# An attention output stage: merged loads, x loaded early, denominators laid out by a 0/1 product, and the projection as three f32r products

## The diff under test

The attention stage stores its two halves with the half as the outer dimension of `scratch_att`, and `x1` now lies in the memory of `v_tok`; x is loaded into it during the last turn of the attention stage, in four parts of 2 MB. The output stage loads each half of a chunk with one DMA of 1 MB, from a ring of three buffers. The reciprocals of the denominators stay in SBUF, are split into a high part rounded to f32r and the rest, and are laid out over the 32 partitions of each head by a product with a 0/1 matrix made from the identity. The weights and the quotients are split in the same manner, and the projection is high x high + low x high + high x low. The loops of the stage are unrolled.

Below, in `stage_output`, the removed lines are not shown (they stand above), nor are the semaphores' declarations.

```diff
-        self.att = nc.dram_tensor("scratch_att", (HEADS, 2, HD, N), F32, kind="Internal").ap()
+        self.att = nc.dram_tensor("scratch_att", (2, HEADS, HD, N), F32, kind="Internal").ap()
...
-                    sp.dma_start(scr.att[head, :, :, at:at + BANK],
+                    sp.dma_start(scr.att[:, head, :, at:at + BANK],
...
+            def load_x(part):
+                sp.wait_ge(v_in, done(HEADS))
+                at = slice(part * UNIT, (part + 1) * UNIT)
+                sp.dma_start(x1[:, :, at], x.rearrange("(k p) n -> p k n", p=P)[:, :, at]).then_inc(x_in, 16)
...
+                    if final and 2 <= place < 6:
+                        load_x(place - 2)
...
+def stage_output(nc, x1, x_in, chan_o, woT, ident_d, scr):
     R2 = 0.5 ** 0.5
+    RING = 3
+    WIDE = N // 2
     with ExitStack() as ctx:
         def sb(name, shape, dt=F32):
             return ctx.enter_context(nc.sbuf_tensor(name, shape, dt))
+        def pb(name):
+            return ctx.enter_context(nc.psum_tensor(name, [P, BANK], F32))
         def sem(name):
             return ctx.enter_context(nc.semaphore(name))
         w = sb("c_w", [P, KC, C])
+        w_hi = sb("c_w_hi", [P, KC, C], F32R)
+        w_lo = sb("c_w_lo", [P, KC, C], F32R)
         bo = sb("c_bo", [P, KC])
         bor = sb("c_bor", [P, KC])
+        ident = sb("c_ident", [P, P])
+        att = sb("c_att", [P, RING, KC, BANK])
+        odd = sb("c_odd", [P, RING, KC, BANK])
+        att_hi = sb("c_att_hi", [P, 2, KC, BANK], F32R)
+        att_lo = sb("c_att_lo", [P, 2, KC, BANK], F32R)
+        dens = sb("c_dens", [P, 2, BANK])
+        inv = sb("c_inv", [P, BANK])
+        inv_hi = sb("c_inv_hi", [P, BANK], F32R)
+        inv_lo = sb("c_inv_lo", [P, BANK], F32R)
+        sel = sb("c_sel", [P, CHUNKS, HEADS, HD], F32R)
+        pinv = [pb(f"c_pinv{k}") for k in range(KC)]
+        pout = [pb(f"c_pout{t}") for t in range(KC)]
...
         @block.sync
         def _(sp):
             for s in range(2):
+                sp.dma_start(dens[:, s, :], scr.att_den[:, s, :].rearrange("h (a n) -> h a n", n=BANK)).then_inc(den_in, 16)
+            sp.dma_start(ident[:], ident_d).then_inc(ident_in, 16)
+            for n in range(CHUNKS):
+                r, at = n % RING, slice(n * BANK, (n + 1) * BANK)
+                if n >= RING:
+                    sp.wait_ge(att_low, n - RING + 1)
+                for s, dst in ((0, att), (1, odd)):
+                    sp.dma_start(dst[:, r, :, :], scr.att[s].rearrange("(k h) d n -> (h d) k n", k=KC)[
+                        :, :, at]).then_inc(att_in[r], 16)
+                if n == 0:
+                    sp.dma_start(w[:], woT.rearrange("(k p) o -> p k o", p=P)).then_inc(w_in, 16)
+                    sp.dma_start(bo[:], chan_o).then_inc(w_in, 16)
         @block.tensor
         def _(pe):
+            def lay_out(n):
+                pe.wait_ge(selected, n + 1)
+                for k in range(KC):
+                    if n:
+                        pe.wait_ge(divided, (n - 1) * KC + k + 1)
+                    lhs = sel[:, n, 4 * k:4 * (k + 1), :]
+                    pe.matmul(pinv[k][:], lhs, inv_hi[:], start=True, stop=False)
+                    pe.matmul(pinv[k][:], lhs, inv_lo[:], start=False, stop=True).then_inc(spread, 1)
+            pe.wait_ge(inv_ready, 1)
+            lay_out(0)
+            pe.wait_ge(w_split, 1)
+            for n in range(CHUNKS):
+                if n + 1 < CHUNKS:
+                    lay_out(n + 1)
+                for t in range(KC):
+                    if n:
+                        pe.wait_ge(added, (n - 1) * KC + t + 1)
+                    if t == 0:
+                        pe.wait_ge(att_high, n + 1)
+                    for k in range(KC):
+                        for lhs in (w_hi, w_lo):
+                            pe.matmul(pout[t][:], lhs[:, k, t * P:(t + 1) * P], att_hi[:, n % 2, k, :],
+                                      start=(k == 0 and lhs is w_hi), stop=False)
+                    if t == 0:
+                        pe.wait_ge(att_low, n + 1)
+                    for k in range(KC):
+                        mm = pe.matmul(pout[t][:], w_hi[:, k, t * P:(t + 1) * P], att_lo[:, n % 2, k, :],
+                                       start=False, stop=(k == KC - 1))
+                    mm.then_inc(mm_done, 1)
         @block.scalar
         def _(act):
+            act.wait_ge(ident_in, 16)
+            rows = ident[:].rearrange("p (h n) -> p n h", n=CHUNKS)
+            for n in range(CHUNKS):
+                act.activation(sel[:, n, :, :], rows[:, n, :].unsqueeze(2).to_broadcast([P, HEADS, HD]),
+                               ACT.Copy).then_inc(selected, 1)
             act.wait_ge(w_in, 32)
+            act.activation(w_hi[:], w[:], ACT.Copy).then_inc(w_high, 1)
+            act.mul(bor[:], bo[:], R2).then_inc(bor_ready, 1)
+            act.wait_ge(bor_ready, 1)
+            act.wait_ge(x_in, 16 * 4)
+            def scale(half):
                 for k in range(KC):
+                    at = x1[:, k, half * WIDE:(half + 1) * WIDE]
                     act.activation(at, at, ACT.Identity, bias=bor[:, k:k + 1], scale=R2).then_inc(scaled, 1)
+            scale(0)
+            for n in range(CHUNKS):
+                act.wait_ge(divided, (n + 1) * KC)
+                if n >= 2:
+                    act.wait_ge(mm_done, (n - 1) * KC)
+                act.activation(att_hi[:, n % 2, :, :], att[:, n % RING, :, :], ACT.Copy).then_inc(att_high, 1)
+                if n == 1:
+                    scale(1)
         @block.vector
         def _(dve):
+            def quotients(n):
+                r = n % RING
+                dve.wait_ge(att_in[r], (n // RING + 1) * 32)
+                dve.tensor_tensor(att[:, r, :, :], att[:, r, :, :], odd[:, r, :, :], ALU.add).then_inc(joined, 1)
+                dve.wait_ge(joined, n + 1)
+                for k in range(KC):
+                    dve.wait_ge(spread, n * KC + k + 1)
+                    dve.tensor_tensor(att[:, r, k, :], att[:, r, k, :], pinv[k][:], ALU.mult).then_inc(divided, 1)
+            def low(n):
+                dve.wait_ge(att_high, n + 1)
+                if n >= 2:
+                    dve.wait_ge(mm_done, (n - 1) * KC)
+                dve.tensor_tensor(att_lo[:, n % 2, :, :], att[:, n % RING, :, :], att_hi[:, n % 2, :, :].bitcast(F32),
+                                  ALU.subtract).then_inc(att_low, 1)
             dve.wait_ge(den_in, 32)
+            dve.tensor_tensor(dens[:, 0, :], dens[:, 0, :], dens[:, 1, :], ALU.add).then_inc(chain, 1)
+            dve.wait_ge(chain, 1)
+            dve.reciprocal(inv[:], dens[:, 0, :]).then_inc(chain, 1)
+            dve.wait_ge(chain, 2)
+            dve.tensor_copy(inv_hi[:], inv[:]).then_inc(chain, 1)
+            dve.wait_ge(chain, 3)
+            dve.tensor_tensor(inv_lo[:], inv[:], inv_hi[:].bitcast(F32), ALU.subtract).then_inc(inv_ready, 1)
+            quotients(0)
+            dve.wait_ge(w_high, 1)
+            dve.tensor_tensor(w_lo[:], w[:], w_hi[:].bitcast(F32), ALU.subtract).then_inc(w_split, 1)
+            low(0)
+            for n in range(CHUNKS):
+                if n + 1 < CHUNKS:
+                    quotients(n + 1)
+                if n * BANK % WIDE == 0:
+                    dve.wait_ge(scaled, (n * BANK // WIDE + 1) * KC)
+                for t in range(KC):
+                    if t == 2 and n + 1 < CHUNKS:
+                        low(n + 1)
+                    dve.wait_ge(mm_done, n * KC + t + 1)
+                    at = x1[:, t, n * BANK:(n + 1) * BANK]
+                    dve.scalar_tensor_tensor(at, pout[t][:], R2, at, ALU.mult, ALU.add).then_inc(added, 1)
...
+    with nc.sbuf_tensor("v_tok", [P, N // P, C], F32) as v_tok, nc.semaphore("x_in") as x_in:
+        x1 = v_tok[:].rearrange("p (k a) c -> p k (a c)", k=KC)
         stage_qkv(nc, x, chan, wqT, wkT, wvT, bv, group_mean, scr, v_tok)
-        stage_attention(nc, scr, v_tok, ident)
-    with nc.sbuf_tensor("x1", [P, KC, N], F32) as x1:
-        stage_output(nc, x, bo, woT, scr, x1)
+        stage_attention(nc, x, scr, v_tok, x1, x_in, ident)
+        stage_output(nc, x1, x_in, bo, woT, ident, scr)
```

More of the change, by code:

```diff
@@ L50, in __init__ @@
         self.rden = nc.dram_tensor("scratch_rden", (2 * GROUPS * HPG, N), F32, kind="Internal").ap()
-        self.att = nc.dram_tensor("scratch_att", (HEADS, 2, HD, N), F32, kind="Internal").ap()
+        self.att = nc.dram_tensor("scratch_att", (2, HEADS, HD, N), F32, kind="Internal").ap()
         self.att_den = nc.dram_tensor("scratch_att_den", (HEADS, 2, N), F32, kind="Internal").ap()
-        self.att_rden = nc.dram_tensor("scratch_att_rden", (HEADS, N), F32, kind="Internal").ap()
 def stage_qkv(nc, x, chan, wqT, wkT, wvT, bv, group_mean, scr, v_tok):
@@ L288, in _, with stage_attention @@
                         last.then_inc(mm_done, 1)
-def stage_attention(nc, scr, v_tok, ident_d):
+def stage_attention(nc, x, scr, v_tok, x1, x_in, ident_d):
     UNIT = 1024
```

(45 more changed lines are left out.)

## The program it belongs to

```python
def _L0_conv_ref(x, gn_w, gn_b, wq, bq, wk, bk, wv, bv, wo, bo):   # HEADS 16, HEAD_DIM 32
    N = H * W                                                      # 4096
    q_in = x
    qn = group_norm(x, gn_w, gn_b)
    vn = group_norm(qn, gn_w, gn_b)
    q = conv1x1(qn, wq, bq)
    k = conv1x1(vn, wk, bk)
    v = conv1x1(vn, wv, bv)
    q, k, v = (to_tokens(q), to_tokens(k), to_tokens(v))
    attn = jax.nn.softmax(jnp.einsum('bhnd,bhmd->bhnm', q, k) * scale, axis=-1)
    out = jnp.einsum('bhnm,bhmd->bhnd', attn, v)
    out = out.transpose(0, 1, 3, 2).reshape(B, C, H, W)
    out = conv1x1(out, wo, bo)
    return (out + q_in) / jnp.sqrt(jnp.float32(2.0))
# the second layer: qkv = w_qkv @ x, depthwise 5x5 and grouped 1x1, ReLU linear attention,
# projection, batch norm, residual
```

## Where the time went without the edit

| what | value |
|---|---|
| median time of 3 runs | 5617.67 us |
| time of the profiled execution | 5617.22 us |
| span of its trace | 5615.4 us |
| busy: TensorE, VectorE, ScalarE, GpSimd | 92%, 72%, 49%, 55% |
| mean granted TensorE clock | 0.967 |
| granted clock, 4100 to 4350 us | 0.64 to 0.76 |
| DMA share and rate, 4100 to 4350 us | 0.27 to 0.38, 100 to 119 GB/s |
| TensorE busy in each 50 us, 4100 to 4350 us | 18.0 to 26.6 us |

### Its profile

The page is one execution under the profiler, slowest core; times in us unless marked ns, Lnnn a source line. Parts: engine busy times, 40 slices in busy tenths (PEclk is TensorE's granted clock), DMA queues, the critical chain, the costliest instruction groups (busy, mean ns, idle before and its releaser), DMA issues. The chain is left out here.

```text
span 5615.4 us, 98850 instructions
## 1 busy us (share of the span) xinstructions
PE 5180.6 (92%) x31784; PEld 2477.6 (44%) x31784; DVE 4026.3 (72%) x5231; ACT 2729.0 (49%) x5079; POOL 3104.6 (55%) x1336
## 2 busy tenths in 40 slices
PE   7989999999999999999999999999634899999977
PEld 3434444444444444444444444444212455555433
DVE  3238888888888888888888888888312677876633
ACT  1115666666666666666666666666400244344401
POOL 0006888888888888888888888888600000000000
PEclk9988999999999999999999999999867999999989
DMA  3230101011001010100010101000133000100164
GB/s 145 105 106 9 26 12 25 12 25 24 13 24 25 12 26 13 25 24 14 23 26 12 25 12 25 24 13 10 43 106 107 10 30 17 34 21 29 40 186 153
DMA packets 103213, 225.84 MB, mean 40 GB/s; under 512 B 14768, under 2 KB 23984, under 8 KB 99632
## 3 DMA queue, kind: packets, MB, share of 16 engines
q1 hardware_dynamic: 98464, 211.79, 12.5%
q10 hardware_dynamic: 4368, 8.65, 0.4%
HBM read 139.39 MB, written 80.48 MB: 39 GB/s over the span
## 5 line engine op out<-in xcount | busy, mean ns | idle before, releaser
L655 DVE TENSOR_REDUCE b_mx<-b_pmax 128x1 f32<-128x512 f32 x4096 | 2566.9, 682 | 535.1 <-PE b_pmax L511 532.4
L632 ACT ACTIVATE b_prob<-b_pscore 128x512 f32<-128x512 f32 x4096 | 2155.5, 602 | 1329.6 <-PE b_pscore L525 1324.5
L491 POOL TENSOR_TENSOR b_sums<-b_sums,b_prob 128x1024 f32<-128x1024 f32 x1024 | 2442.8, 2386 | 531.5 <-DVE b_sums L680 358.7
L511 PE MATMUL b_pmax<-b_kst,b_qst 96*128 96x512 f32 x4096 | 1773.2, 436 | 52.7 <-DVE b_mx L655 31.1
L525 PE MATMUL b_pscore<-b_qst,b_kst 98*128 98x512 f32 x4096 | 1658.4, 406 | 20.5 <-issue 12.8
L511 PEld LDWEIGHTS b_pmax<-b_kst,b_qst 96*128 96x128 f32 x4096 | 779.9, 190 | 1126.2 <-DVE b_mx L655 983.0
L538 PE MATMUL b_pout<-b_prob,b_vst 128*32 128x512 f32 x8192 | 1095.8, 607 | 0.0
L525 PEld LDWEIGHTS b_pscore<-b_qst,b_kst 98*128 98x128 f32 x4096 | 778.3, 190 | 396.3 <-issue 227.4
L485 POOL TENSOR_TENSOR b_sums<-b_prob 128x1024 f32<-128x1024 f32 x256 | 612.4, 2392 | 451.9 <-ACT b_prob L632 447.2
L1258 DVE SCALAR_TENSOR_TENSOR d_dsum<-d_ypad,d_dw,d_dsum 128x2048 f32<-128x2048 f32 x288 | 681.7, 2367 | 10.2
L1041 POOL TENSOR_TENSOR d_num_w<-d_vks,d_mask 128x128 f32<-128x128 f32 x8 | 5.6, 699 | 762.9 <-ACT d_vks L1219 762.9
(11 more groups left out here) (115 smaller groups left out, 2191.6 us busy)
## 6 DMA issues: line engine op xcount, KB each, us to landing
b_kst<-scratch_kh SPq DMA_DIRECT2D x32, 512.0 KB, 9.3
b_qst<-scratch_qh SPq DMA_DIRECT2D x128, 128.0 KB, 2.5
scratch_att<-b_outn SPq DMA_DIRECT2D x128, 128.0 KB, 2.3
scratch_num<-d_num SPq DMA_DIRECT2D x64, 256.0 KB, 2.0
f_num<-scratch_num SPq DMA_DIRECT2D x8, 2048.0 KB, 10.2
f_rden<-scratch_rden SPq DMA_DIRECT2D x64, 256.0 KB, 9.5
a_x<-in_x SPq DMA_DIRECT2D x4, 2048.0 KB, 14.7
scratch_qh<-a_high SPq DMA_DIRECT2D x8, 1024.0 KB, 4.0
```

The costliest lines, as they stand in the source:

```text
L491: pool.tensor_tensor(acc, acc, p[:, step, :], ALU.add).then_inc(pool_added, 1)
L511: pe.matmul(pmax[max_bank(place_of(u, m))][:], qst[0:SUMS, b, t * P:(t + 1) * P], kst[0:SUMS, par, j * BANK:(j + 1) * BANK], start=True, s ...
L632: act.activation(prob[:, kt % PBUF, half * BANK:(half + 1) * BANK], pscore[score_bank(hs)][:], ACT.Exp, scale=SCALE).then_inc(exped, 1)
L655: dve.tensor_reduce(mx[:, t, j:j + 1], pmax[max_bank(place_of(u, m))][:], AX.X, ALU.max).then_inc(max_read, 1)
```

## On the chip

The kernel now needs 3.6% less time.

| | before | after |
|---|---|---|
| median time | 5612.82 us (4 runs, 5606.56 to 5618.09) | 5412.00 us (4 runs, 5404.67 to 5415.76) |
| ratio | | 0.9641, 95% interval 0.9624 to 0.9658 |
| span of the trace | 5615.4 us | 5408.7 us |
| mean granted TensorE clock | 0.967 | 0.983 |
| last copy of the attention stage ends | 4036.5 us | 4027.7 us |

The stage gives back 198.3 us, the medians differ by 200.8 us. In the traces the attention stage also ends 8.8 us earlier. That difference is not at one place: the copies of the output in that unchanged loop are 1.3 us later than before at 504 us, 4.6 us earlier at 2014 us and 8.7 us earlier at 3525 us.

The account below looks back on a forecast made before the run. The prediction took the output stage to be bound by its loads; afterwards 27 us start, 108 us chunks, 3 us last sums and 5 us cold clock make 143 us for 328, 185 us less: 5433 us, range 5413 to 5470 us.

Parts of the forecast that it names:

- bound by its loads: Output stage: a 512-pixel chunk is 16 us of products behind 18.7 us of idle TensorE; the half sums wait 28 us.
- the merged form: Output stage loads: 128 partitions merged into one dimension for the remaining 16 MB, 2 MB a chunk in some 10 us.
- x and the reciprocals: Output stage: the change takes out x (8 MB) and the broadcast reciprocals (8 MB).
- x costs nothing in the attention stage: Last attention units: x loads fall where the queues are nearly idle and cost nothing.
- the longest of the three: Output stage, per chunk: TensorE at 12 to 16 us exceeds VectorE and loads, some 10 us each, and gets full clock.
- layout and quotients would hide: Output stage: layout of chunk n+1 and its quotients hide behind the products of chunk n.
- the TensorE term: Output stage products: eight chunks at 13.5 us, 108 us, plus 5 us for some cold clock.
- The sum: Output stage: 27 us before the first product, 108 us of chunks, 3 us last sums, 5 us cold clock: 143 us.
- my estimate of 0.22 to 0.28 us: Output stage: spacing of f32r instructions on TensorE at full clock; 56 of them a chunk take 12 to 16 us.
- The other terms: Output stage: loads, inversion and weight splitting before the first product 27 us; the last sums 3 us.
- The way to a slower kernel: Output stage: reloaded weights don't hide, TensorE at half clock, 448 instructions at 0.8 us: 60 us slower, 5678 us; slower 0.02.

## Review

### Why the direction was right, and why the time came out below the range

The prediction was 5433 us with a range of 5413 to 5470 us, the time is 5412.0 us.

**What bound the stage.** I said that the output stage (it adds the two halves of the attention output, divides, multiplies by the weights and adds x) was bound by its loads. That was right. VectorE waited 244.4 us of the stage's 328.5 us for the halves of the attention output, and now 1.2 us. The main cause of the gain is the form of these loads. With four heads as the outermost dimension the 16 DMA engines were busy 0.26 of the time and moved 99 GB/s; with the 128 partitions as one dimension the share was 1.0 and the rate 365 GB/s while the first chunks were loaded. With this form alone put into the old kernel it took 5483.0 us beside 5614.1 us, and its stage 202 us in place of 328. With the old form put back into the new kernel it took 5487.0 us, at 0.26 and 100 GB/s; the same small loads with the partitions merged took 5414.3 us. So the form is worth 127 us of the 198 us that the stage gained. The other 71 us come from the rest of the change together: x loaded early, reciprocals spread by a product, f32r products, a third buffer. The third buffer was not tried by itself.

**What the form was worth.** The prediction named the merged form, but priced it by a 2 MB load that landed in 10.2 us (about 200 GB/s). The rate was 365 GB/s. It made no difference here, since 10 us a chunk were already below the products.

**x and the reciprocals.** I counted both as taken out of the stage. That is so, but they are not worth alike. With x loaded in the stage again the kernel took 5424.6 us and the stage 7 us more, all of it before the first product. With the reciprocals broadcast from DRAM again it took 5460.4 us and the stage 41 us more. That x costs nothing in the attention stage was right as far as the traces show: its four loads of 2 MB land in 8.1 us (median), the copies of the output there stay 55.4 us apart, beside 55.5 before, and the attention stage ended at 4027.7 us with these loads and at 4027.3 us without them.

**The pace of TensorE.** I said that TensorE would be the longest of the three and would get its full clock, and that layout and quotients would hide. All three hold: it is busy for all of 4070 to 4130 us at a granted clock of 1.00, VectorE for some 15 of each 20 us. With plain f32 products the chunk took 15.6 us and the kernel 5423.4 us, although VectorE had some 20 us less to do.

**The step that failed** is the size of the TensorE term. The sum had eight chunks at 13.5 us, 108 us, and 5 us more for a cold clock, 113 us; from the first product to the last TensorE took 101.1 us. Three things make the 12 us:

- An f32r instruction starts 0.228 us behind the last at the full clock. That lies in my estimate of 0.22 to 0.28 us, but 13.5 us for 56 instructions stand for 0.241 us. Eight chunks of 12.8 us are 102.4 us, 5.6 us less.
- The products that lay out the reciprocals of the first two chunks, 16 instructions, run ahead of the first product, within its 28.4 us. The sum had them in its eight chunks, 3.6 us.
- The half clock costs about 2 us, not 5: the first twelve instructions take 4.9 us (4056.02 to 4060.90 us), and twelve take 2.7 us at the full clock.

The other terms: 28.4 us to the first product (I said 27), 0.7 us for the last sum (I said 3). Together that is 130.2 us in place of 143, and the stage gave back 198.3 us in place of 185. Of the 21 us between prediction and time, 13 lie here. A further 5 us come from the base: I subtracted from 5617.67 us, and the median with one more run is 5612.82 us. The last 3 us lie within the spread of the runs, and so does the 1 us by which the time lies outside the range: the runs after go from 5404.67 to 5415.76 us.

**The way to a slower kernel** was priced wrong too. I put 0.8 us for each of 448 instructions if TensorE stayed at half clock. At a granted clock of 0.50 they start 0.42 us apart, so 448 of them would take some 190 us and the stage some 220 us, an estimate from these rows. The half clock alone would have left the stage about 107 us faster than before.

**f32 beside f32r.** The Trainium skill, "FP8 and Floating Point Precision", section "TensorE Precision Notes", says that true FP32 takes four passes through the array. The trace agrees roughly, if an f32r product is taken as one pass: in the stretches at full clock the two instructions of a plain product take 0.429 us each, 0.858 us in all, which is 3.8 times the 0.228 us of an f32r product. So three f32r products, 0.684 us, are 0.8 of a plain one. By that alone 0.174 us are won on each of 128 products, 22 us; 7.0 us of it go into splitting the weights and the first quotients before the first product, and the stage gains 13.3 us in all. The remaining 2 us fit the clock. With plain products TensorE went from the layouts to the first product at 4046.66 us without a pause, and the granted clock was 1.00 from 4048 to 4060 us; with f32r products it had been idle for 3.5 us before the first product at 4056.02 us, and the granted clock was 0.50 from 4056 to 4060 us.

### What to carry to other kernels

Where loads wait in the queues and the DMA share stays near 0.25, look at the outermost dimension of the transfers before their number or their bytes: here an order of dimensions in DRAM that lets 128 partitions merge was worth 127 us of a stage of 328, and loads of 256 KB in that order were as good as loads of 1 MB. Look at both ends of a new order: the same change left the stores into that buffer at a share of 0.13 in place of 0.58, which was free only because nothing waited for them. Once the loads are fast, ask again what sets the pace; only then did the cheaper product pay, and moving x out of the stage was then worth 7 us. The parts of such a change hide each other. Put back one by one, the old form of the loads, the broadcast reciprocals, the plain products and the load of x in the stage cost it 72, 41, 13 and 7 us, 133 us in all, of a gain of 198 us.

### What was not expected of the hardware

- The merged loads ran at 365 to 368 GB/s with all DMA engines busy, while the 2 MB loads of the last stage, whose partitions merge too, landed in 10.2 us beside other loads, some 200 GB/s.
- The products began at half clock although 16 layout products had run shortly before, in two groups of eight with idle time between and behind them. The instructions start 0.42 us apart until 4059.2 us and 0.23 us apart from 4060.9 us on. Both groups of layouts ran at half clock but for the end of the first (granted clock 0.83 from 4043 to 4044 us).
- A store whose outermost dimension is the two halves showed a DMA share of 0.13 and 41 GB/s; with 64 partitions in one dimension it had shown 0.58 and 135 GB/s.
- Issuing loads can hold up an engine that also computes: with the broadcasts issued by ScalarE, the first eight took it 21 us, and of its idle time before the rounding of the quotients 58.5 us stand under "issue", where it waited for nothing else that the profile shows.
